# Two tiles' partial sums ahead of the last turns and products, at the seam between two graph layers

**Profile.** How to read it: one execution, slowest core, us unless ns; L and a number is a source line. 1 busy time by engine, 2 the same in 40 slices (tenths; PEclk the granted TensorE clock), 3 DMA queues, 4 the chain that set the end, 5 groups by cost and what they waited for, 6 DMA issues and landing times. The chain is left out here.

```text
span 1200.9 us, 20020 instructions
## 1 busy us (share of the span) xinstructions
PE 1083.4 (90%) x6592; PEld 938.1 (78%) x6592; DVE 728.6 (61%) x2103; ACT 408.2 (34%) x908; POOL 608.4 (51%) x659
## 2 busy tenths in 40 slices
PE   3787889999999999979799999999991899999966
PEld 2566767888888888868588888888881799999955
DVE  8999994024444544434267777777777355555537
ACT  4668865412222222212122222222221233333347
POOL 6777777777777777760002211212213455555525
PEclk9999999999999999999799999999996899999989
DMA  6999830134334333131156553644535622222237
GB/s 242 315 389 379 334 126 2 62 124 152 111 124 151 110 110 112 56 110 55 61 221 186 173 180 129 205 149 151 196 130 191 202 72 72 72 72 73 74 91 263
DMA packets 80164, 180.80 MB, mean 151 GB/s; under 512 B 29042, under 2 KB 58364, under 8 KB 74044
## 3 DMA queue, kind: packets, MB, share of 16 engines
q1 hardware_dynamic: 48792, 151.67, 35.6%
q0 software_dynamic: 19776, 15.76, 4.9%
q10 hardware_dynamic: 11492, 12.07, 3.1%
HBM read 122.12 MB, written 57.33 MB: 149 GB/s over the span
## 5 line engine op out<-in xcount | busy, mean ns | idle before, releaser
L499 POOL DMA_INDIRECT weights_by_cell<-w_cell,cell x391 | 393.7, 1007 | 134.0 <-issue 120.7
L1317 PE MATMUL ps<-w 128*128 128x256 f32 x1300 | 301.1, 385 | 1.1 <-ACT w L970 1.1
L1317 PE MATMUL ps<-x_rows,w 128*128 128x256 f32 x1250 | 283.6, 381 | 6.6 <-DMA w<-weights_by_cell 6.6
L1317 PEld LDWEIGHTS ps<-w 128*128 128x128 f32 x1300 | 241.2, 192 | 32.1 <-ACT w L970 2.6
L1317 PEld LDWEIGHTS ps<-x_rows,w 128*128 128x128 f32 x1250 | 234.7, 191 | 38.2 <-DMA w<-weights_by_cell 7.8
L558 POOL TENSOR_TENSOR x_rows<-hot,beta_b 128x256 f32<-128x256 f32 x25 | 18.1, 722 | 298.9 <-DVE hot L848 298.9
L1653 DVE TENSOR_SCALAR hidt<-ps,b1t 128x128 f32<-128x128 f32 x232 | 65.3, 344 | 88.4 <-PE ps L1503 88.4
L1503 PEld LDWEIGHTS ps<-xt,w1s 128*128 128x128 f32 x880 | 106.8, 192 | 5.1 <-ACT w1s L1572 2.3
L1515 PE MATMUL ps<-w,hidt 128*128 (+1 forms) x464 | 109.8, 379 | 0.0
L1503 PE MATMUL ps<-xt,w1s 128*128 128x128 f32 x880 | 107.2, 275 | 1.9 <-ACT xt L1578 1.9
L1418 POOL DMA_INDIRECT expert_rows_by_token<-yb,ids x58 | 57.3, 988 | 92.4 <-DVE yb L1668 92.1
(11 more groups left out here) (245 smaller groups left out, 1487.5 us busy)
## 6 DMA issues: line engine op xcount, KB each, us to landing
w<-weights_by_cell SPq DMA_DIRECT2D x46, 1600.0 KB, 7.1
weights_by_cell<-w SPq DMA_DIRECT2D x26, 1600.0 KB
w<-in_L_ffn_w_dram SPq DMA_DIRECT2D x32, 512.0 KB, 9.6
weights_by_cell<-w_cell,cell POOLq DMA_INDIRECT x391
w<-in_x_dram ACTq DMA_DIRECT2D x1, 3072.0 KB
hot<-in_x_dram ACTq DMA_DIRECT2D x24, 128.0 KB, 8.1
normalised_rows<-hot ACTq DMA_DIRECT2D x24, 128.0 KB, 6.6
out_dram<-w SPq DMA_DIRECT2D x24, 128.0 KB
```

The source lines that it names most:

```text
L499: pool.indirect_dma_start(adj[:, :], bass.IndirectOffsetOnAxis(ap=cell[0:m, c:c + 1].bitcast(U32), axis=0), w_cell[0:m, n, half * CH + j:h ...
L1317: mm = pe.matmul(bank(k % 2, 0, D), ring[:, place_of(k), s * P:(s + 1) * P], tab[q][:, s, :], start=(s == 0), stop=(s == NT - 1))
```

**Old kernel.**

| | us |
|---|---|
| median of 3 runs | 1203.29 |
| lowest and highest of them | 1202.8, 1206.59 |
| profiled execution, its own time | 1202.58 |
| span of its trace | 1200.9 |

**Task.**

```python
for W, b, g, be in ((W1, b1, ln_g1, ln_b1), (W2, b2, ln_g2, ln_b2)):
    h_res = h
    xw = h @ W                                   # "turn" and "product"
    msg = (dis[row] * ew * dis[col])[:, None] * xw[row]
    agg = segment_sum(msg, col, num_segments=N)  # "part sums" and "combine"
    h = agg + (dis * dis)[:, None] * xw + b
    h = relu(layernorm(h, g, be)) + h_res        # "finish"
x = x + h
x = x + moe(layernorm(x))                        # 16 experts, 2 per token
```

**Patch.** TensorE's program between layer one and tile 28 is written out in a function of its own. It runs steps 0 to 22 of tile 26, with the combine of tile 25 and turn and product 22 at the places they had, then steps 0 to 22 of tile 27, then turn and product 23, turn and product 24, then steps 23 and 24 of tile 26 and steps 23 and 24 of tile 27, and then the combine of tile 26, which stood at step 8 of tile 27. The loop over k passes over tiles 26 and 27. The programs of the other engines are as they were.

```diff
+                def part_sum(k, s):
+                    mm = pe.matmul(bank(k % 2, 0, D), ring[:, place_of(k), s * P:(s + 1) * P], tab[1][:, s, :],
+                                   start=(s == 0), stop=(s == NT - 1))
+                    if s == NT - 1:
+                        mm.then_inc(ov_ps, 1)
+
+                def first_of_layer_2():
+                    early = NT - 2
+                    for k in (VT, VT + 1):
+                        pe.wait_ge(loaded[place_of(k)], 16 * loads_of(k))
+                        pe.wait_ge(ov_ready, k - 1)
+                        for s in range(early):
+                            if k == VT:
+                                if s == 7:
+                                    combine(VT - 1)
+                                if s == 8:
+                                    turn(NT + NT - 3)
+                                if s == 12:
+                                    product(NT + NT - 3)
+                                pe.wait_ge(tab_ready[1], s + 1)
+                            part_sum(k, s)
+                    for s in range(early, NT):
+                        turn(NT + s)
+                        product(NT + s)
+                    for s in range(early, NT):
+                        pe.wait_ge(tab_ready[1], s + 1)
+                        part_sum(VT, s)
+                    for s in range(early, NT):
+                        part_sum(VT + 1, s)
+                    combine(VT)
+
@@
                 for k in range(1, 2 * VT):
                     q, t = order(k)
+                    if k == VT:
+                        first_of_layer_2()
+                    if VT <= k < VT + 2:
+                        continue
@@
-                        if k == VT:
-                            if s == 8:
-                                turn(NT + NT - 3)
-                            if s == 12:
-                                product(NT + NT - 3)
-                            if s >= NT - 2:
-                                turn(NT + s)
-                                product(NT + s)
-                            pe.wait_ge(tab_ready[1], s + 1)
```

**Forecast.** TensorE was taken to bound layer two, with 13.5 us lost at the seam to waits and half clock; less 3.04 us of left-over waits, 10.45 us off the median 1203.29 gave 1192.8, range 1190.8 to 1197.0.

**Effect.** The edit saved 1.0% of the run time.

The changed kernel takes 1190.62 us (median of four runs, 1189.05 to 1192.16), the kernel before 1203.34 beside it: a ratio of 0.990, with a 95% interval of 0.9882 to 0.9919. That is 12.7 us less. The interval excludes no change; the gain is 1.0%. The predicted 1192.8 is 2.2 us above the measured time, and the low end of the range, 1190.8, is 0.2 us above it as well.

What follows compares the result with a forecast made beforehand.

Steps and rivals of the forecast that it cites:

- The bound: Layer two is bound by TensorE from its third tile on, so whatever makes it begin earlier carries through.
- The moved steps: Tile 27's first 23 steps take 9.94 us ahead of turn 23 and fill the 5.15 us wait for node tile 24.
- my layout: The seam priced at full clock from step 22 of tile 26 to tile 28: 17.5 us after, 27.98 before.
- The left-over waits: Behind the moved steps, waits of 0.63, 0.92, 0.29 and 1.20 us remain, 3.04 us in all.
- The predicted seam of 10.45 us: Tile 28 starts at 588.52 and not at 598.97 us, 10.45 us earlier.
- The clock: In the new stretch TensorE idles at most 1.2 us at a time, so full clock was taken.
- the first rival: The clock falls all the same at the seam: 3.45 us lost, gain 7.0, time 1196.3; chance 0.13.
- The queue of loads: SP's loads of tiles 29 and 30 and the expert weights, issued close together, cost nothing; tile 29 has 14.3 us.
- the sum: 14.48 us of work and 3.04 of waits in the new stretch, 17.5 us against 27.98 before.
- the scatter of the median: In the range's low end of 1190.8: 1.0 us for this, beside 1.0 for waits a third smaller.

Runs made afterwards that it cites:

- pair: The kernel before with turn and product 24 directly behind turn and product 23, ahead of step 23 of tile 26; 1200.11 us, 4.7 less.
- spread: The changed kernel with tile 27's steps laid in pieces between the turns, products and last steps of tile 26; 1188.42 us, 13.6 under the kernel before.
- filler: The kernel before with 12 matmuls of no use between turn 23 and product 23, its order otherwise kept; 1197.42 us, 4.6 less.
- early15: The changed kernel with 15 steps of tile 27 ahead of turn 23, not 23, the other ten behind tile 26's last step; 1191.07 us.
- latecomb: The changed kernel with the combine of tile 26 at step 4 of tile 28 in place of behind tile 27; 1194.09 us.
- early8: The changed kernel with eight steps of tile 27 ahead of turn 23, not 23, and 17 behind tile 26's last step; 1197.69 us.
- early0: The changed kernel with no step of tile 27 ahead of turn 23, the rest of the new order kept; 1199.20 us.

**Why the prediction came out as it did.**

**The bound.** Right as far as it can be seen. The stretch from the combine of tile 27 to the end keeps its length, but only within a scatter of 3.8 us. The medians add to that: distances shorter by 4.0 (pair), 10.2 (the change) and 13.5 us (spread) came with times shorter by 4.7, 11.7 to 12.7 and 13.6.

**The moved steps.** Right to 0.01 us at their end: turn 23 starts 18.58 us behind the combine of tile 25 (560.15 to 578.73), by my layout 580.93 - 562.34 = 18.59.

**The left-over waits.** Right, product 24 at +1.96 us behind product 23 (I had 2.00), the combine at +6.32 (I had 6.08). The 0.24 us that I had too few are the price of starting again after a stop: the product's record has 1.13 us and not 1.03, ACT reads it 1.17 us after its start and not 1.06, and likewise step 24. The predicted seam of 10.45 us was therefore 10.2.

**The clock.** The forecast of full clock was right in all six profiles whose order covers the hole or fills it (the change twice, filler, early15, latecomb, spread), and the first rival did not come about in them. Early8 shows where it does: there a stop of 2.54 us with work on both sides of it was enough. No run has a stop between 1.1 and 2.5 us. The rule that short idle times between groups of matmuls make the clock swing (the Trainium skill, "TensorE: Matmul & The Clock Gate", the section on PSUM-queue depth-cycling) did not hold for stops of 0.47 to 1.10 us here. Early8's trace doesn't bear it out either: the clock fell once, behind one longer stop, and made no swing.

**The queue of loads.** Right: three transfers issued within 1.2 us of each other, all landed 2 to 4 us before the first was wanted, no wait.

**What the sum didn't see.** It was made of totals, before and after, and so was right without saying what each edit does. I would have given all of it to the moved steps. The runs divide it otherwise: the turns and products in a row alone take 3.4 to 4.0 us, partly through the clock that comes back sooner and partly through two waits less, and the moved steps the remaining 6 (early0 at 35.80 to 36.32, the change at 29.87). The combine behind tile 27 adds nothing (pair at 36.09 has it at its old place, early0 has not). By cause and not by edit, the 10.2 us are 4.8 of half clock, which filler gives back without any reordering, and 5.4 of waits (filler at 35.24, the change at 29.87).

**The step that was off** is the size of the scatter: "and another 1.0 for the scatter of the median". It put the low end of the range 0.2 us too high. The median moved 12.7 us, with 2.2 us ahead of the seam and 1.2 behind in its profile, and layer one's wait for loads alone varies from 4.3 to 8.4 us between profiles. The three measurements with this seam differ from the kernel before by 12.7, 11.7 and 10.3 us. Whether their mean, 11.6, holds a real 1 us beyond the seam's 10.2 is not settled: the interval of each includes 10.2.

**What to carry to other kernels.**

When an engine stands in a hole that another engine's chain opens, lay work of the next tile there, but only as much as the hole takes: what is left over covers the later waits (15 steps did what 23 did, and the eight saved paid for the next chain). Where TensorE has lost its clock, look at the short stops behind the hole too: here two waits of 0.56 us fewer came with a clock that was back 6.8 us sooner, and were worth 3.4 to 4.0 us. Measure such a change between two instructions that enclose it, in the profile: the distance repeated within 0.01 us for the changed kernel and within 0.6 us where the clock fell, so 1.3 us were plain there, and could not be told in the times.

**What the hardware showed that was not expected.**

- 12 useless matmuls made the kernel 4.6 us faster, by keeping the granted clock at 1.00.
- The low clock lasted 13.7 us in both profiles of the old order, though TensorE was idle for only 5.2 us in the hole and worked through most of the time behind it. With one stop behind the hole in place of three it lasted 6.8 in all three profiles, and in early8 3.4. No length in between came up in the six profiles in which it fell.
- The clock can fall after the idle time that causes it: in early8 TensorE was at work again from 582.64, and the clock fell within 583 to 584.
- The first matmuls behind a stop are longer at full clock as well: a product that had to wait took 1.13 us (the change, filler), one that had not 1.03 (spread).
